# Layer 2's attention: GpSimd zeroes the masked probabilities, in place of mask products in the scores

## What was changed

With `select=True`, given for layer 2 alone, the mask products of the score units are left out, the exponential is taken of the unmasked diagonal blocks, and GpSimd writes zeros above the diagonal of the four diagonal blocks of `PT` in each group, with an affine select over 128 partitions x (4 heads x 128). The value products wait for the select (`kept`) instead of for the exponential. GpSimd's preparation of the next stage's weights (`following.prepare`) stays in its program, ahead of the selects of the last group.

```diff
-def attend(nc, tag, nk, entry, o_d, following=None):
+def attend(nc, tag, nk, entry, o_d, following=None, select=False):
...
+            def select_keys(n):
+                for j in range(NT):
+                    pool.wait_ge(exp_ready, n * UNITS + (4, 6, 7, 8)[j])
+                    diagonal = PT[n % 2][:, :, OFF[j]:OFF[j] + P]
+                    pool.affine_select(diagonal, diagonal, [[0, GH], [1, P]], ALU.is_ge, 0.0, base=0,
+                                       channel_multiplier=-1).then_inc(kept, 1)
+
+            if select:
+                for n in range(NGR - 1):
+                    select_keys(n)
             if following:
                 following.prepare(pool)
+            if select:
+                select_keys(NGR - 1)
...
-                        pe.matmul(out[:, f], KS[i][:, heads[f], j * P:(j + 1) * P], QS[i][:, heads[f], j * P:S],
-                                  start=(f == e), stop=False)
-                    ins = pe.matmul(out[:, e:e + together, 0:P], identb[:],
-                                    MB[:, 1].unsqueeze(1).to_broadcast([P, together, P]), start=False, stop=True)
+                        ins = pe.matmul(out[:, f], KS[i][:, heads[f], j * P:(j + 1) * P], QS[i][:, heads[f], j * P:S],
+                                        start=(f == e), stop=select and f == e + together - 1)
+                    if not select:
+                        ins = pe.matmul(out[:, e:e + together, 0:P], identb[:],
+                                        MB[:, 1].unsqueeze(1).to_broadcast([P, together, P]), start=False, stop=True)
...
-                pe.wait_ge(exp_ready, (n - 1) * UNITS + (4, 6, 7, 8)[j])
+                if select:
+                    pe.wait_ge(kept, (n - 1) * NT + j + 1)
+                else:
+                    pe.wait_ge(exp_ready, (n - 1) * UNITS + (4, 6, 7, 8)[j])
...
-    attend(nc, "d_", 1, entry, o2, following=front)
+    attend(nc, "d_", 1, entry, o2, following=front, select=True)
```

More of the change, by code:

```diff
@@ L1892, in attend @@
         exp_ready = sem("exp_ready")
+        kept = sem("kept")
         pv_done = sem("pv_done")
```

## The program it belongs to

```python
keys = jnp.repeat(xk, N_REP, axis=1)
values = jnp.repeat(xv, N_REP, axis=1)
scale = 1.0 / jnp.sqrt(jnp.float32(HEAD_DIM))
scores = jnp.einsum('bhsd,bhtd->bhst', xq, keys) * scale
causal = jnp.tril(jnp.ones((seq, seq), dtype=bool))[None, None]
scores = jnp.where(causal, scores, -jnp.inf)
probs = jax.nn.softmax(scores, axis=-1)
out = jnp.einsum('bhst,bhtd->bhsd', probs, values)
```

## The kernel as it stood

| what | before |
|---|---|
| median of 3 runs | 2253.14 us (2251.91 to 2258.24) |
| profiled execution, its own time | 2265.05 us |
| its span | 2263.3 us |
| mean granted TensorE clock | 0.951 |
| PE, DVE, ACT, POOL busy, share of the span | 93%, 52%, 32%, 15% |
| score products of `d_` (512), first and last start | 785.7 and 1142.4 us |
| mask products of the scores, `d_` | 352, of 128, 256 and 512 columns (8, 2 and 1 a group) |
| exponentials of `d_` (192), idle before them, for the mask products | 137.1 us |

### Its profile

One profiled execution on the slowest core, in us unless ns is written; L12 is line 12 of the kernel. 1 busy time (PEld: TensorE's weight loads), 2 busy tenths in 40 slices (PEclk: granted clock), 3 DMA queues, 4 the chain that ended last, 5 costly groups with the idle time before them and its releaser, 6 DMA issues. The chain is left out here.

```text
span 2263.3 us, 30821 instructions
## 1 busy us (share of the span) xinstructions
PE 2098.1 (93%) x10053; PEld 1255.7 (55%) x10054; DVE 1166.2 (52%) x3020; ACT 722.3 (32%) x1202; POOL 333.2 (15%) x482
## 2 busy tenths in 40 slices
PE   8999999899889599999989799996999799999899
PEld 3444444455545377777644344443666577777644
DVE  1446356787756467667500255424333666767323
ACT  1111111354312055555510022210223355555510
POOL 1000010123235000000021022202343000000050
PEclk9999999999989589999989899997999799999999
DMA  7030110121248457776544226559644377677582
GB/s 285 0 116 0 56 56 1 56 88 56 73 137 165 125 95 120 118 118 117 111 189 167 95 92 186 182 153 323 157 141 147 73 126 129 123 126 131 136 274 88
DMA packets 144867, 278.90 MB, mean 123 GB/s; under 512 B 56973, under 2 KB 67349, under 8 KB 131894
## 3 DMA queue, kind: packets, MB, share of 16 engines
q1 hardware_dynamic: 132966, 243.65, 42.4%
q0 software_dynamic: 6560, 21.50, 3.6%
q10 hardware_dynamic: 5248, 12.59, 1.6%
HBM read 188.22 MB, written 85.26 MB: 121 GB/s over the span
## 5 line engine op out<-in xcount | busy, mean ns | idle before, releaser
L2014 ACT ACTIVATE d_PT<-d_pS 128x1024 f32<-128x1024 f32 (+1 forms) x192 | 166.3, 882 | 139.9 <-PE d_pS L2132 137.1
L2014 ACT ACTIVATE g_PT<-g_pS 128x1024 f32<-128x1024 f32 (+1 forms) x192 | 166.1, 882 | 130.2 <-PE g_pS L2132 128.1
L2052 DVE CUSTOM_DVE_ANT_0 d_MS<-d_pX,d_MASK 128x512 f32<-128x512 f32 (+1 forms) x256 | 152.6, 623 | 96.3 <-PE d_pX L2114 91.2
L2052 DVE CUSTOM_DVE_ANT_0 g_MS<-g_pX,g_MASK 128x512 f32<-128x512 f32 (+1 forms) x256 | 152.5, 623 | 91.8 <-PE g_pX L2114 86.6
L1810 PE MATMUL f_pA<-f_W,f_XT 128*128 128x512 f32 x384 | 175.8, 600 | 12.3 <-DMA f_RBIAS<-in_rbias 12.3
L2114 PE MATMUL d_pX<-d_KS,d_QS 96*128 96x256 f32 (+3 forms) x512 | 165.2, 390 | 22.1 <-DVEq L2044 19.9
L2114 PE MATMUL g_pX<-g_KS,g_QS 96*128 96x256 f32 (+3 forms) x512 | 162.3, 382 | 12.4 <-DVEq L2044 10.0
L2130 PE MATMUL d_pS<-d_QS,d_KS 104*128 104x256 f32 (+3 forms) x512 | 136.9, 346 | 4.4 <-DMA d_QS<-d_MR 4.1
L2130 PE MATMUL g_pS<-g_QS,g_KS 104*128 104x256 f32 (+3 forms) x512 | 133.9, 340 | 2.8 <-DMA g_QS<-g_MR 2.4
L496 PE MATMUL a_pO<-a_MW,a_SG 128*128 128x512 f32 x256 | 119.8, 604 | 0.0
L2114 PEld LDWEIGHTS d_pX<-d_KS,d_QS 96*128 96x128 f32 x512 | 87.1, 201 | 55.8 <-issue 27.7
(11 more groups left out here) (392 smaller groups left out, 3638.9 us busy)
## 6 DMA issues: line engine op xcount, KB each, us to landing
d_QS<-c_q SPq DMA_DIRECT2D x64, 256.0 KB, 4.4
d_KS<-c_k SPq DMA_DIRECT2D x128, 128.0 KB, 5.7
g_QS<-f_q SPq DMA_DIRECT2D x64, 256.0 KB, 4.4
g_KS<-f_k SPq DMA_DIRECT2D x128, 128.0 KB, 5.6
m_W<-in_w SPq DMA_DIRECT2D x12, 1024.0 KB, 19.1
j_ys<-j_Y SPq DMA_DIRECT2D x48, 256.0 KB, 3.2
f_v<-f_V SPq DMA_DIRECT2D x4, 1088.0 KB, 4.6
g_V<-f_v SPq DMA_DIRECT2D x32, 136.0 KB, 2.9
```

Source lines behind the costliest of these rows:

```text
L2014: act.activation(PT[i % 2][:, heads[0]:heads[-1] + 1, OFF[j]:OFF[j] + N], scores_of(u), ACT.Exp, scale=SCALE).then_inc(exp_ready, 1)
L2052: dve.tensor_tensor_reduce(MS[:, u, 0:N], maxima_of(i * TOPS, u)[:, 0], MASK[:, S - N:S], 1.0, -BIG, ALU.add, ALU.max, MX[:, t, h:h + 1]). ...
```

## On the chip

The edit saved 0.76% of the run time.

| what | after |
|---|---|
| median of 7 runs | 2238.6 us (2228.3 to 2244.35) |
| before, on the same chip, 7 runs | 2252.19 us (2249.33 to 2259.23) |
| ratio after to before | 0.9924, 95% interval 0.9906 to 0.9943 |
| profiled execution, its own time, and its span | 2240.66 us, 2239.0 us |
| PE, DVE, ACT, POOL busy, share of the span | 92%, 52%, 32%, 19% |

The kernel became faster by 0.76%, about 17 us of 2252 (interval 13 to 21). The two profiled executions differ by more, 24.3 us of span, because the one of before, at 2265.05 us, was longer than any of the seven runs in the table; where the 7 us between these figures come from is told at the end.

A forecast was written before the change was run, and what follows sets the result against it. The prediction took TensorE to bound layer 2's attention: 33 us of mask products, less 5 for waits for DVE's maxima and 2 at the stage's end, gave 26 us saved. It forecast 2227 us, range 2217 to 2242.

The forecast's parts named there:

- The direction: Whole kernel: taking 11 mask products a group off TensorE makes it faster; faster by over 0.3% had chance 0.86.
- the bound: Layer 2's attention, steady state from 830 to 1110 us: TensorE sets the pace, busy for all 70.00 us.
- The price of a mask product: Score units: 0.07 or 0.06 us to the next start per 128 columns; about 1.0 us a group, 33 over 32.
- What doesn't come back: Mainly a group's first half, where TensorE already waits for DVE's maxima: 5 us taken off the gain.
- GpSimd: Four selects a group take at most 5 us of 10 and hide, with at least 3 us before the value products.
- The end of the stage: Last group's selects queue behind GpSimd's preparation of the next stage's weights, into the last value products: 2 us added.
- The way to end slower: GpSimd's selects at 3 us each make a group 12 us, kernel about 2285 us; slower by over 0.3% had chance 0.09.

## Review

### Why the prediction came out as it did

**The main cause.** In the stage of layer 2's attention TensorE's instruction stream set the pace, and 11 mask products a group left it. With the mask products left out and no select at all the kernel took 2232.3 us (ratio to before 0.9919); with the selects added and the mask products kept it took 2256.7 us (1.001, interval 0.9994 to 1.0026); with both parts, as the change has it, 2238.6 us (0.9924). So the gain of about 17 us is the mask products', and GpSimd's selects cost nothing that these runs can see. Only about half of what the mask products took came back: a group fell by 0.59 us of 1.28, and the rest went into waits of TensorE for DVE's maxima.

**The direction: right; the bound: right in the main.** The prediction read a TensorE busy for 70.00 of 70 us at a granted clock of 1.00 and concluded that what leaves its stream shortens the kernel. It did: the period of a group, the time from one group of four heads to the next, fell from 10.94 to 10.35 us. But TensorE busy without a gap did not mean that DVE had slack at each hand-off: with DVE's reductions cut to 64 keys and all mask products in place, the period fell from 10.94 to 10.46 us.

**The price of a mask product: right in kind, too low in size.** The prediction took the distance to the next start, 0.06 to 0.07 us for 128 columns, and not the recorded length of 0.23 us, and so 1.0 us a group. By the steps of TensorE's program with the mask products and without them it was about 1.28 us: with the six score units of a group (the score products of two or four heads with 128 keys each) counted from 0, it was 0.24 in score unit 4, 0.42 in units 5 and 0, and 0.62 in units 1 to 3. When the order of TensorE's program was changed in the same way in both kernels, the one with mask products had a period of 11.33 us and the one without 10.29, a difference of 1.04 us although the latter waited 0.2 us more for DVE. In score unit 3, for one, two mask products of 128 columns were worth 0.17 us (0.52 us against 0.35) and not 0.13. Why a mask product took more than the distance behind it was not tested.

**What doesn't come back: the mis-sized term.** The prediction took 5 us off for TensorE's waits for DVE's maxima. They took about 0.66 us a group, some 21 us in 32 groups. This is the term that failed, and with it the sum: 26 us forecast, about 17 measured (2227 us against 2238.6, inside the range). The price was too low as well, some 41 us in 32 groups where 33 were forecast, and the two errors pull against each other; that the time still fell into the range owes something to that luck. The place was named in part only. In the first half of a group, where TensorE's weight loads were already seen waiting for maxima, that wait did grow (from 0.30 to 0.52 us ahead of score unit 3) and cost 0.16 us. The larger losses came at two places that showed no such wait before, because the mask products filled the time: score unit 4, whose two masks of 256 columns covered DVE's maxima of the two units before it (its step took 2.04 us with them and 2.05 without, 0.24 us lost), and the transposes of the negated maxima, which now come before DVE has split them (0.54 us where it was 0.29; their weight loads wait 10.8 us in 250 us, and not at all before). With DVE's maxima cut to 64 keys in the changed kernel both losses were gone: the stretch of score unit 4 was 0.24 us shorter than with maxima cut in the same way and the mask products in place, and the transposes came after 0.26 us. DVE's part of a group hadn't changed in the change itself: its masked maximum over 512 columns takes 690 ns in both traces.

**GpSimd: right in kind, too dear in size.** The estimate was at most 5 us of selects a group, from a two-operand product at 1.24 us; a select takes 0.637 us, 2.5 us a group, and in the group read from the timeline the last one that the value products need had ended 2.85 us ahead of them. The Trainium skill, "GPSIMD Engine Reference", section 4.1, says that a one-input elementwise operation on GpSimd runs at about line rate while a two-input one is about half as fast as on VectorE; that the one-input select is the quicker of the two on GpSimd, 0.637 against 1.24 us for the same 512 elements a partition, agrees.

**The end of the stage: 2 us that did not appear.** The prediction added 2 us for the last group's selects. They do queue behind GpSimd's preparation of the next stage's weights, as foreseen, but that ends at 1116.85 us, before the last exponentials. The rows of GpSimd after the change:

```profile
1115.58 1.27 POOL L2274 TENSOR_TENSOR e_BB<-e_BB,e_SB 128x512 f32<-128x512 f32 x1
1116.81 1.21 POOL L2038 TENSOR_SCALAR_AFFINE_SELECT d_PT<-d_PT 128x512 f32<-128x512 f32 x2
1118.30 1.32 POOL L2038 TENSOR_SCALAR_AFFINE_SELECT d_PT<-d_PT 128x512 f32<-128x512 f32 x2 [0.28 <-ACT d_PT L2015]
```

From the start of the last value products to DVE's last product it is 4.05 us before (1142.86 to 1146.91) and after (1118.21 to 1122.26).

**The way to end slower**, as the prediction had it, was a select of 3 us or more. At 0.637 us it was far off.

### What to carry to other kernels

Price work that leaves a saturated engine by the distance between starts and not by recorded lengths, over the whole step that holds it, as the distance behind the removed product told only 1.04 of 1.28 us here; then walk through the group and ask at each hand-off whether the other engine finishes as early as the work will now want it: a busy engine hides the waits that its removed work was covering. A mask that is a fixed pattern was cheaper here on an idle GpSimd than as extra products on a busy TensorE, and its result was not needed for some 3 us. Moving the order of products can shift such a wait rather than remove it: two moves here gained the changed kernel 0.06 us a group and cost the kernel before 0.39, as the moved work had been covering a wait itself.

### What the runs showed of the hardware

- DVE was not slowed by GpSimd working beside it on the same partitions: its maxima over 512 and 384 columns take 690 and 556 ns in the trace before, where GpSimd is idle, and 690 and 556 ns after, where GpSimd is busy for a quarter of the time. The Trainium skill, "SBUF — State Buffer", section "SBUF: two separate sides", describes an exclusive lock between the two engines for DVE operations in a 2-port mode, or with two inputs in SBUF against a GpSimd operation that reads SBUF; DVE's operation here has one input in PSUM and one in SBUF, and the trace agrees that no lock is felt.
- The stage doesn't begin in the same way in each execution. In the window from 785 to 800 us the granted clock was 0.50 (1.2 GHz) in the profile before, 0.79 after, 0.91 with selects and mask products together, and 1.00 (2.4 GHz) in the profile without selects and mask products. In the profile before TensorE had been busy for 2.79 of the 20 us from 740 to 760 and for 4.03 of the next 10. The stage's score products began at 785.7 us before and 785.6 after, but the first value product came at 807.5 us before and at 800.2 after, 7.3 us that belong to the execution as far as these profiles can tell: the kernel with selects and mask products, no faster than before by its time, had it at 799.0. These are about the 7 us by which the two profiled spans differ more than the times.
